# Convolution outputs handed to channel order by requests inside SBUF instead of over DRAM

**Profiler page.** The page is one execution under the profiler, slowest core; times in us unless marked ns, Lnnn a source line. Parts: engine busy times, 40 slices in busy tenths (PEclk is TensorE's granted clock), DMA queues, the critical chain, the costliest instruction groups (busy, mean ns, idle before and its releaser), DMA issues.

```text
span 713.0 us, 10310 instructions; the slowest of 8 cores (699.7 to 713.0 us)
## 1 busy us (share of the span) xinstructions
PE 569.2 (80%) x4028; PEld 303.8 (43%) x4028; DVE 523.4 (73%) x765; ACT 322.0 (45%) x427; POOL 359.5 (50%) x193
## 2 busy tenths in 40 slices
PE   0867527999977887979988977998966988898695
PEld 0456525775746622323332322332421334566564
DVE  3338943443486439999999999999999998776511
ACT  0219500323374263635935832935834815345331
POOL 4013321221100036899999996899998952221001
PEclk9995555999967799989999999999996999879969
DMA  7910055000103038932145892110201100000000
GB/s 154 248 32 18 3 130 140 1 0 1 42 17 75 17 93 209 240 91 81 40 114 144 205 216 54 41 49 31 59 30 29 27 0 2 1 2 12 13 0 23
DMA packets 28561, 47.88 MB, mean 67 GB/s; under 512 B 18185, under 2 KB 19330, under 8 KB 27586
## 3 DMA queue, kind: packets, MB, share of 16 engines
q1 hardware_dynamic: 28514, 47.23, 26.0%
HBM read 42.20 MB, written 5.01 MB: 66 GB/s over the span
## 4 chain that ended last, share of the span: by engine, by line
DVE 29%; issue 19%; PE 14%; ACT 3%; POOL 0%; DVEq 0%; ACTq 0%
DVE s_banks L1579 12%; DVE s_state L1590 10%; PE s_banks L1396 2%; PE s_banks L1358 2%; PE s_banks L1939 2%; PE s_banks L1933 1%; DVE w_bias L1745 1%; DVE w_peak L2083 1%; DVE s_c_rep L2079 1%; PE s_banks L1867 1%; DVE s_c_rep L2085 1%; ACT s_c_rep L2040 1%; DVE w_w_n_part L134 1%; PE s_banks L1847 1%; PE s_banks L1353 1%
## 5 line engine op out<-in xcount | busy, mean ns | idle before, releaser
L1664 POOL TENSOR_TENSOR s_state<-s_state,s_c_rep 128x1024 f32<-128x1024 f32 x95 | 222.8, 2376 | 32.2 <-DVE s_state L1590 31.9
L1396 PE MATMUL s_banks<-s_state,ident 128*128 128x512 f32 x384 | 190.6, 628 | 0.9 <-POOL s_state L1664 0.9
L1590 DVE TENSOR_TENSOR_SCAN s_state<-s_decay,s_banks 128x1024 f32<-128x1024 f32 x75 | 171.5, 2287 | 2.8 <-ACT s_decay L1478 0.3
L1396 PEld LDWEIGHTS s_banks<-s_state,ident 128*128 128x128 f32 x384 | 74.2, 199 | 106.0 <-issue 80.1
L1478 ACT ACTIVATE s_decay<-s_dt,s_a_neg 128x1024 f32<-128x1024 f32 x75 | 85.3, 1144 | 40.9 <-DVE s_state L1590 40.4
L1579 DVE TENSOR_TENSOR s_banks<-s_dx,s_banks 128x1024 f32<-128x1024 f32 x75 | 90.7, 1209 | 7.1 <-PE s_banks L1347 5.0
L1353 PE MATMUL s_banks<-s_rows,s_sel 96*128 96x512 bf16 x138 | 44.4, 405 | 42.0 <-DVE s_state L1590 42.0
L1478 ACT ACTIVATE s_banks<-s_dt,s_a_neg 128x1024 f32<-128x1024 f32 x21 | 23.5, 1119 | 84.6 <-DVE s_state L1590 84.6
L1353 PEld LDWEIGHTS s_banks<-s_rows,s_sel 96*128 96x128 bf16 x138 | 11.8, 101 | 93.8 <-DVE s_state L1590 70.4
L1652 POOL TENSOR_TENSOR s_b_rep<-s_dx,s_b_rep 128x1024 f32<-128x1024 f32 x21 | 49.8, 2372 | 0.0
L1590 DVE TENSOR_TENSOR_SCAN s_state<-s_banks,s_b_rep 128x1024 f32<-128x1024 f32 x21 | 47.6, 2265 | 0.0
(11 more groups left out here) (248 smaller groups left out, 949.8 us busy)
## 6 DMA issues: line engine op xcount, KB each, us to landing
s_c_rep<-scratch_rows SPq DMA_DIRECT2D x120, 128.0 KB, 4.4
s_b_rep<-scratch_rows SPq DMA_DIRECT2D x84, 128.0 KB, 2.8
tw_chunk<-in_tw SPq DMA_DIRECT2D x5, 1152.0 KB, 18.0
tw_chunk<-in_tw SPq DMA_DIRECT2D x2, 1536.0 KB, 27.1
scratch_parts<-s_part SPq DMA_DIRECT2D x2, 768.0 KB, 4.1
scratch_rows<-s_rest SPq DMA_DIRECT2D x2, 512.0 KB, 3.1
x<-in_x SPq DMA_DIRECT2D x2, 384.0 KB, 4.0
scratch_mix<-b_acc SPq DMA_DIRECT2D x3, 256.0 KB, 2.7
```

What stands on the lines that cost most here:

```text
L1396: last = nc.tensor.matmul(ysum[:, half(h)], k.ident[:, :], state[:, t % RING, half(h)], start=(n == 0), stop=(n == NS - 1))
L1590: nc.vector.tensor_tensor_scan(state[:, t % RING, :], factor, term, 0.0, ALU.mult, ALU.add).then_inc(scanned, 1)
L1664: nc.gpsimd.tensor_tensor(state[:, t % RING, :], state[:, t % RING, :], c_rep[:, n, :], ALU.mult).then_inc(weighted, 1)
```

**Starting point.**

| | us |
|---|---|
| time, median of 3 runs | 715.69 (714.73 to 717.3) |
| the profiled execution, its own time | 714.88 |
| span of its slowest core (core 3) | 713.0 |
| spans of the 8 cores | 699.7 to 713.0 |
| TensorE busy in the span | 569.2 (80%) |
| VectorE busy in the span | 523.4 (73%) |
| ScalarE / GpSimd busy | 322.0 / 359.5 |

**Reference program.**

```python
# block 1
ctx_all = 0
for l, kw in enumerate((dw0_w, dw1_w, dw2_w)):       # 3x3, 5x5, 7x7
    ctx = gelu(dwconv(ctx, kw))
    ctx_all = ctx_all + ctx * gates[..., l:l + 1]
ctx_all = ctx_all + gelu(ctx.mean((1, 2), keepdims=True)) * gates[..., 3:4]
x1 = shortcut + (q * (ctx_all @ h_w + h_b)) @ proj_w + proj_b
...
# block 2
c = dwconv(c * lt, conv_w) + conv_b                  # 7x7, 96 channels
z = gelu(g) * concatenate([i, c])
out = z @ fc2_w.T + fc2_b + shortcut
```

**Change tried.** A bank is moved by eight requests, each of which writes four channels straight from their 128 partitions (4 channels x 32 rows) to the four channel partitions of the target, 32 KB. In the first stage SyncE issues all requests of the first two banks, and SyncE and ScalarE issue four each of the last. In the third stage both queues issue four of every bank. The first two banks of the third stage are multiplied into the gate by one instruction over 64 partitions instead of two over 32, and the warming products go from 12 to 4. The scratch tensor is gone.

```diff
+def by_channels(queue, dst, src, bank, groups, done):
+
+    for g in groups:
+        first = (bank * GB + g) * CG
+        queue.dma_start(dst[first:first + CG].rearrange("c h b w -> c h (b w)"), src[:, bank * GB + g].rearrange("p b w -> p (b w)")).then_inc(done, 16)
...
                 for bank in range(BANKS):
                     sp.wait_ge(late, 2 * (bank + 1))
-                    sp.dma_start(bank_of(d["mix"], bank), groups(acc, bank).rearrange("p g b w -> p g (b w)")).then_inc(stored[bank], 16)
-                for bank in range(BANKS):
-                    sp.wait_ge(stored[bank], 16)
-                    sp.dma_start(mt.mix[bank * 32:(bank + 1) * 32], d["mix"][bank * 32:(bank + 1) * 32]).then_inc(mt.loaded, 16)
+                    by_channels(sp, mt.mix, acc, bank, range(GB // 2) if bank == BANKS - 1 else range(GB), mt.loaded)
...
                 for bank in range(BANKS - 2, BANKS):
                     over_image(bank)
+                act.wait_ge(late, 2 * BANKS)
+                by_channels(act, mt.mix, acc, BANKS - 1, range(GB // 2, GB), mt.loaded)
...
-                pe.wait_ge(mt.loaded, 16 * BANKS)
+                pe.wait_ge(mt.loaded, 16 * GB * BANKS)
...
                 for bank in range(BANKS):
                     sp.wait_ge(out_ready, bank + 1)
-                    sp.dma_start(bank_of(d["mix"], bank), groups(out, bank).rearrange("p g b w -> p g (b w)")).then_inc(stored, 16)
-                    sp.wait_ge(stored, 16 * (bank + 1))
-                    rows = slice(bank * 32, (bank + 1) * 32)
-                    sp.dma_start(cv[rows, :, :, :], d["mix"][rows]).then_inc(cv_loaded[bank], 16)
+                    by_channels(sp, cv, out, bank, range(GB // 2), cv_loaded[bank])
...
                 for m in range(B):
-                    pe.wait_ge(z_done, BANKS + m)
+                    pe.wait_ge(z_done, 2 + m)
...
                     spread(act, nc.scalar.copy, "act", bank)
+                for bank in range(BANKS - 1):
+                    act.wait_ge(out_ready, bank + 1)
+                    by_channels(act, cv, out, bank, range(GB // 2, GB), cv_loaded[bank])
                 act.wait_ge(joined, 1)
                 nc.scalar.activation(sc.wc[:, :, :], wc_ps[0:C, 0:DIRS * C].rearrange("c (o j) -> c o j", o=DIRS), ACT.Copy).then_inc(wc_ready, 1)
+                act.wait_ge(out_ready, BANKS)
+                by_channels(act, cv, out, BANKS - 1, range(GB // 2, GB), cv_loaded[BANKS - 1])
...
-                def gate_input(bank, images):
-                    rows = slice(bank * 32, (bank + 1) * 32)
+                def gate_input(rows, images):
...
                 for bank in range(BANKS - 1):
-                    dve.wait_ge(cv_loaded[bank], 16)
-                    gate_input(bank, slice(0, B))
+                    dve.wait_ge(cv_loaded[bank], 16 * GB)
+                gate_input(slice(0, 64), slice(0, B))
                 late_residual(1)
-                dve.wait_ge(cv_loaded[BANKS - 1], 16)
+                dve.wait_ge(cv_loaded[BANKS - 1], 16 * GB)
                 for m in range(B):
-                    gate_input(BANKS - 1, slice(m, m + 1))
+                    gate_input(slice(64, C), slice(m, m + 1))
...
-WAIT_WARM = 12
+WAIT_WARM = 4
...
-    scratch = {"gates": [4, H, B, W], "mix": [C, H, B, W]}
+    scratch = {"gates": [4, H, B, W]}
```

More of the change, by code:

```diff
@@ L408, in focal_convs @@
         summed, pooled, glob_done = ph.sem("summed"), ph.sem("pooled"), ph.sem("glob_done")
-        stored = [ph.sem(f"stored{bank}") for bank in range(BANKS)]
         groups = lambda t, bank: t[:, bank * GB:(bank + 1) * GB]
@@ L883, in gated_convs @@
         late_fc1, late_gelu, late_z, late_fc2, late_x = (ph.sem(n) for n in ("late_fc1", "late_gelu", "late_z", "late_fc2", "late_x"))
-        cleared, stored = ph.sem("cleared"), ph.sem("stored")
+        cleared = ph.sem("cleared")
         std_ready, newton = ph.sem("std_ready"), ph.sem("newton")
@@ L1085, in _ @@
                 for bank in range(BANKS - 1):
-                    dve.wait_ge(cv_loaded[bank], 16)
-                    gate_input(bank, slice(0, B))
+                    dve.wait_ge(cv_loaded[bank], 16 * GB)
+                gate_input(slice(0, 64), slice(0, B))
                 late_residual(1)
-                dve.wait_ge(cv_loaded[BANKS - 1], 16)
+                dve.wait_ge(cv_loaded[BANKS - 1], 16 * GB)
                 for m in range(B):
-                    gate_input(BANKS - 1, slice(m, m + 1))
+                    gate_input(slice(64, C), slice(m, m + 1))
                 for m in range(B):
                     add_input(m)
-def bank_of(mix, bank):
-    return mix[bank * GB * CG:(bank + 1) * GB * CG].rearrange("(g c) h b w -> (c h) g (b w)", c=CG)
 def scan_view(t, order):
```

**Estimate beforehand.** Both hand-overs were taken to lie on the path, with nothing later able to absorb the gains: 2 us at the first and 3.7 us at the second, about 5.7 us off 715.7, so 710 us, range 706.5 to 714.

**Outcome.** New time over old: 1.0084, so slower.

The change made the kernel slower: 722.58 us against 715.81 us (medians of 6 runs each); 710 us had been forecast. The ratio is 1.0084, with a 95% interval of 1.0047 to 1.0120. The profiled execution took 719.58 us.

What follows compares the result with a forecast made beforehand.

Steps and rivals of the forecast that it cites:

- Issue at the first hand-over: First hand-over: last four requests a queue go out from about 97.8, about 0.4 us each; next stage starts about 1.5 us earlier.
- The 2 us counted as a gain: First hand-over: earlier next stage, and its weight load no longer sharing engines with 768 KB of sums; 2 us gained.
- Transport at the second hand-over: Second hand-over: four requests a queue issue in about 1.7 us and land about 3 us after issue, about 231.
- the 4.5 that were forecast: Second hand-over: the last bank's gate, at 235.20 before, starts about 4.5 us earlier; 3.7 us counted.
- The saved pass: Second hand-over: gating the first two banks at once saves one VectorE pass of about 2.3 us.
- The warming: Second hand-over: the warming products, 5.49 us for twenty-four, fall to a third, listed with the gains.
- 0.8 us for a lower clock: Behind the second hand-over: part of the 4.5 us may go to TensorE's lower clock during scan preparation, leaving 3.7 us.
- The way named for a slower end: Both hand-overs: a queue's requests land serially, four make 11 us; gate near 238, first loses 1 us; about 720 us; slower 0.07.

**Why the prediction was wrong.**

710 us was forecast, a gain of 5.7 us, and the kernel became 0.84% slower by the means of its runs (medians 722.58 against 715.81 us). The main cause is twofold. At the first hand-over, 24 small requests need longer to issue than one store and one load a bank, and they hold back the next stage's weight load, on which TensorE waits: from the last sums to the first projection product it is 11.73 us instead of 8.35. Behind the second hand-over, with four warming products instead of twelve (products of a constant, repeated in the wait), TensorE prepares the scan at the lower level of its clock, 1.2 GHz: 12.09 us instead of 9.64. With the first hand-over put back over DRAM the ratio to the kernel before fell from 1.0084 to 1.0032 (0.9991 to 1.0073), with twelve warming products to 1.0026 (0.9994 to 1.0059), with both to 0.9968 (0.9943 to 0.9994). Each single interval is wide; the kernel with both leaves no loss.

**Issue at the first hand-over: mis-sized.** In the change each bank goes in eight requests of 32 KB. The forecast priced a request at 0.42 us, the issue of a weight load, and saw only the last four on each queue behind the sums. SyncE had twenty, at 0.55 us at least and up to 1.0, and took 12.97 us for them (slowest core). The first sixteen were not through when the last bank became ready, so the last issue ended 6.3 us after that, where the forecast meant 1.7. That the weight load, and not the sums, releases TensorE was read rightly; but then whatever lengthens SyncE's stream there lengthens the wait. The load itself was to land sooner, no longer beside 768 KB of sums: it took 4.7 us instead of 5.4, but 3.1 in the kernel with that hand-over back over DRAM, so a gain from this isn't shown. The 2 us counted as a gain came out as a loss of 3.4.

**Transport at the second hand-over: mis-sized.** The forecast let the requests land 3 us after issue, because a whole bank of 256 KB had landed so quickly from DRAM. But a request that writes four channel partitions doesn't move like one that writes 32. While both queues had requests waiting, the rate stood at 72 GB/s with a DMA share of 0.32; with two channels a request it was 36 GB/s and 0.16; with one channel no request waited for engines. The rate goes with the channels that a request writes, so 256 KB cost 256 / 72 = 3.6 us at the least. With only the last bank sent it was 1.2 us to the first packet and 5.7 us to the last (means of the cores), as the rate fell to 32 GB/s for a while near the start. Even so the last bank took 7.34 us from ready to gated, and in the changed kernel, behind the requests of two other banks, 8.65. The Trainium skill ("DMA: Bandwidth & Descriptors", "Why a DMA increments its semaphore by 16 and not by 1") states that a DMA runs on the largest number of engines, up to 16, that divides the slowest dimension of both sides. By that rule a destination of four channels means four engines, two channels two, and one channel, where the 32 rows become the slowest dimension, sixteen; the halving from 72 to 36 GB/s agrees, and so do the packets of 4 bytes that a request leaves in the DMA records: 4, 2 and 16. What rate sixteen engines would give was not seen, because the issue set the pace there.

**What the road over DRAM really cost.** In the kernel before (core 3), the last bank's store went out at 229.04, 3.1 us after the bank was ready, since SyncE was still waiting for the bank ahead of it; store and load then took 6.2 us together, up to the gate at 235.20:

```profile
229.04 0.42 SPq L918 DMA_DIRECT2D scratch_mix<-d_out  x1
...
232.27 0.30 SPq L921 DMA_DIRECT2D d_cv<-scratch_mix  x1
```

On the mean of the cores it was 2.5 us of waiting and 6.5 us for the two passes. So the passes over DRAM are shorter than the direct requests (6.5 against 7.3 us alone); the direct ones only avoid the waiting in line, and in the changed kernel they queue behind each other for 1.3 us. That is why 0.4 us remained of the 4.5 that were forecast.

**The saved pass: worth nothing.** The forecast also counted one pass of VectorE, about 2.3 us, as saved by gating the first two banks at once. In both kernels these passes ended 1 us or more before the last bank's gate began. Before, VectorE waited 2.79 us for the second bank; with the change it waited 5.22 us for both and began their joint pass at 232.34:

```profile
231.73 2.28 DVE L1056 TENSOR_TENSOR gg<-gg,d_cv 32x2048 f32<-32x2048 f32 x1 [2.79 <-DMA d_cv<-scratch_mix]
```

**The warming: wrong sign.** The forecast listed the shorter warming among the gains and set aside 0.8 us for a lower clock. TensorE does not need the warming to end sooner, since it waits for the gate anyhow. The term came out as a loss of 2.4 us. In the kernel before, the twelve products ran at a granted clock of 0.50 (229 to 235 us, core 3) and ended 1.4 us ahead of the gated ones; the clock rose as they ended (0.93 from 235 to 237), and the gated products began at the full clock. With four products the clock had fallen to 0.50 before these began, and it stayed there through 4.14 us of idle time and 7.14 us of gated products (core 4). So the idle time is not what lowered it: in the five kernels with four products that were run, the gated ones took 7.14 or 7.15 us on all 40 cores, with idle times from none to 7.9 us. With twelve they took 3.81 to 5.60 us on 22 of 24 cores; on the other two, after more than 4 us of idle time, 7.14. So after twelve products the clock was mostly up when the gated ones began, and after four it never was; why it rises after the one and not after the other is not shown. The Trainium skill ("TensorE: Matmul & The Clock Gate", "What's actually happening") states that the throttled clock is the default and activity lifts it; the rise at the end of the twelve products agrees, but on core 0 of the run with only the last bank sent TensorE worked for 15.9 of the 16 us from 220 to 236 and the clock stayed at 0.50, so activity alone did not lift it here.

**The way named for a slower end** was that requests of one queue land one after another, at 2.7 us or more each. They share one rate instead, which makes about 0.45 us a request (32 KB at 72 GB/s). Its 720 us came near the measured time by luck: it had the last bank gated 3 us later, which came 0.4 us sooner, 1 us lost at the first hand-over, where it was 3.4, and nothing lost to the warming.

**What stays open.** From the scan's first product to the end it took 469.1 us on the mean of the cores with the change and 466.5 before; with only the first hand-over put back it was 469.0, with only the warming put back 466.5. This went with the warming in these four. But with only the last bank sent, and four warming products, it was 466.3 with four channels a request (468.1 with two, 468.6 with one), and in the kernel before cores 1 and 7 took 468.3 us where the other six took 465.6 to 466.0. So the longer time neither needs the short warming nor always follows it. Whether the warming or the chance of where the clock falls within the scan makes the 2.6 us was not settled.

**What to carry to other kernels.**

Before one large transfer is cut into small ones, price a request by its issue, and count the whole queue of them, not the last few; then ask what the same queue must issue next. Look at which dimension is outermost on both sides: a direct copy onto four partitions can be slower than two passes over DRAM. And before you shorten products that only keep TensorE at work in a wait, read the granted clock of what follows them: here their length cost nothing, as they ended before the wait did.

**What the runs showed of the hardware.**

A request inside SBUF of 128 rows of 256 bytes took 0.55 us to issue with a free queue, and 0.7 to 1.1 us where the engines were behind, while the store of a whole bank with 1024 such rows took 0.42 us. A request of 32 rows took 0.56 to 0.65 us. So the issue time doesn't follow the number of rows. In the run with only the last bank sent, the rate dropped from 49 to 32 GB/s soon after the start, at the same or a higher DMA share; this was not tried further.
